# Delta-rule layers: exponentials from PSUM, one head at a time, with the negated maximum as bias

## The chip, the cores and the metric

The kernel runs on one core of a Trainium2 chip. The metric is the device time of one execution in microseconds (us), lower is better. The engines are TensorE (PE, with its weight loads PEld), VectorE (DVE), ScalarE (ACT), GpSimd (POOL) and SyncE (SP, which issues the DMAs). Each runs its own instructions in order and waits for the others on semaphores. TensorE's matmuls read SBUF and write PSUM, eight banks of 512 fp32 columns.

## What is computed

An audio tower of two layers on 16 sequences of 254 steps and 128 features: a convolutional mixer, a Mamba block, two mixtures of experts, and an attention block that holds two delta-rule layers with a feed-forward block between them. The change touches the two delta-rule layers alone:

```python
def delta_rule(q, k, v, beta):
    def step(W, inp):
        qt, kt, vt, bt = inp
        wk = jnp.einsum('bhde,bhe->bhd', W, kt)
        v_new = bt * (vt - wk)
        W = W + jnp.einsum('bhd,bhe->bhde', v_new, kt)
        return (W, jnp.einsum('bhde,bhe->bhd', W, qt))
    ...

q, k, v, beta = jnp.split(qkvb, [D, 2 * D, 3 * D], axis=-1)   # 8 heads of D = 64
q = jax.nn.softmax(q, axis=-1)
k = jax.nn.softmax(k, axis=-1)
beta = jax.nn.sigmoid(beta)
attn = delta_rule(q, k, v, beta)
```

The softmax of q and k is taken per step and head over 64 values: maximum, exponential of the difference, sum, and a product with the sum's reciprocal.

## The kernel before

`fast_weights` computes one delta-rule layer. A sequence is cut into two chunks of 127 steps (u = 0, 1), which lie on the partitions; the 8 heads of 64 lie along the free axis, so that k or q of a chunk is a tile of 127x512. Within a chunk the recurrence becomes a triangular system. Its diagonal blocks of 32 are inverted on DVE in 62 half-steps (`go_on`: a product into lane_p, L2133, and an addition into lane_x, L2126), for all heads, chunks and blocks at once, after the blocks went through DRAM by DMA to lie one per partition.

The work is a pipeline over the sequences. Stage b prepares sequence b (projections, softmax, turned copies, the triangular matrices), inverts the blocks of b - 1, and solves and applies b - 2. There are 18 stages a layer: 0 only prepares, 1 also inverts, 2 to 15 do all three (the full stages), 16 and 17 drain. Nothing but the text of the program sets the order: each engine has a function `stage` whose calls stand in the order that it runs them, and on DVE the half-steps of `go_on` stand between the other steps, so that DVE doesn't stand still.

The names and lines for one full stage, in the order of PE:
- PE projects k of both chunks, beta, and q of both chunks into PSUM banks (L1708), v (L1719), and the output of an earlier sequence (`project_out`, L1900).
- DVE takes the maximum per head (`maximum`, L2057) and subtracts it on the way from PSUM to k_rows or q_rows (`shift`, L2066). ACT replaces these by their exponential (`exp`, L1951). DVE adds them up per head (`sums`, L2072) and takes the reciprocal (`inverse_sums`, L2078). From that and beta comes kb_scale (L2084).
- POOL makes kb_first or kb_last from k_rows (L1667), then scales k_rows (L1669) and q_rows (L1673) in place by the reciprocals.
- PE turns these tiles (L1731), ACT copies them out (L1956), PE forms the triangular matrix (`sum_a`, L1746), ACT copies it to a_t (L1962), and SP sends it to DRAM (L1613) and back to lane_a (L1621). The inverse goes by SP to DRAM (L1629) and comes back as x_rows (L1637).
- For sequence b - 2, DVE transposes x_rows into x_turned (`turn_blocks`, L2100), PE forms the blocks below the diagonal (`below_blocks`, L1777), ACT copies them (`below`, L2008), and PE forms the corner blocks (`corner_blocks`, L1793). From there come the solves (L1807, L1820, L1832), with DVE's correction of rhs in between (`rest`, L2091), the state and the outputs. DVE adds a projected output to r (`add_outputs`, L2115); `corner_blocks` waits for that too, as they share a bank.
- PE multiplies k with q (`sum_qk`, L1762), and DVE masks the products (`mask_qk`, L2106), which frees the banks for the next stage's projections.

PE's order holds `project_out`, turn of kb_first, `below_blocks`, turn of k, `corner_blocks`, turn of k, turn of kb_last, and then the solves. ACT's order holds the exponentials of k (with the one of beta between them), the copy of the blocks below, the exponential of q of the first chunk, six copies, the exponential of q of the second chunk, and the other copies.

Of the kernel before, what the change touches and what calls it, by code (L numbers as in the profile page):

```python
# [29 lines left out]
C = L // 2  # L30
# [1456 lines left out]
def fast_weights(k, layer, weights, loaded, n_loaded):  # L1487
# [29 lines left out]
    with ExitStack() as ctx:  # L1517
# [3 lines left out]
        def sem(name):  # L1521
# [57 lines left out]
            "proj_k", "proj_q", "proj_v", "proj_beta", "top_k", "top_q", "shift_k", "shift_q",  # L1579
            "exp_k", "exp_q", "total_k", "total_q", "recip_k", "recip_q", "rows_k", "rows_q",  # L1580
# [101 lines left out]
        def _(pe):  # L1682
# [10 lines left out]
            def stage(b, par, prepares, inverts, substitutes):  # L1693
# [40 lines left out]
                def sum_a(u):  # L1734
# [4 lines left out]
                    if u == 0:  # L1739
                        pe.wait_ge(s["shift_q"], c + 2)  # L1740
# [173 lines left out]
                turn("k", 0, k_rows[0], TURN_K[0], "rows_k", "shift_k", c + 1)  # L1914
                corner_blocks()
                turn("k", 1, k_rows[1], TURN_K[1], "rows_k", "shift_k", c + 2)
# [25 lines left out]
        def _(act):  # L1942
            load_exp_ln(act)

            def stage(b, par, prepares, inverts, substitutes):
                c = b * 2

                def exp(name, u, rows):
                    if prepares:
                        act.wait_ge(s["shift_" + name], c + u + 1)  # L1950
                        act.activation(rows[0:C], rows[0:C], ACT.Exp).then_inc(s["exp_" + name], 1)  # L1951
# [52 lines left out]
                exp("k", 1, k_rows[1])  # L2004
                if substitutes:
# [4 lines left out]
                exp("q", 0, q_rows[0])  # L2010
# [6 lines left out]
                exp("q", 1, q_rows[1])  # L2017
# [22 lines left out]
        def _(dve):  # L2040
# [4 lines left out]
            def stage(b, par, prepares, inverts, substitutes):  # L2045
                c = b * 2
                bank_of = {"k": PROJ_K, "q": PROJ_Q}
                rows = {"k": k_rows, "q": q_rows}
# [5 lines left out]
                def maximum(n, u):  # L2054
                    if prepares:
                        dve.wait_ge(s["proj_" + n], c + u + 1)
                        dve.tensor_reduce(top[n][u][:, :, :], heads(bank[0:C, bank_of[n][u], :]), AX, ALU.max)\  # L2057
                            .then_inc(s["top_" + n], 1)

                def shift(n, u):  # L2060
                    if prepares:
                        dve.wait_ge(s["top_" + n], c + u + 1)
                        if n == "k":
                            dve.wait_ge(s["turn_k"], c)
                            dve.wait_ge(s["kb"], c)
                        dve.tensor_tensor(rows[n][u][0:C], heads(bank[0:C, bank_of[n][u], :]),  # L2066
                                          wide(top[n][u][:, :, :]), ALU.subtract).then_inc(s["shift_" + n], 1)
# [375 lines left out]
```

## Time and profile before

| | |
|---|---|
| time, median of 3 runs (lowest to highest) | 2874.54 us (2865.54 to 2876.14) |
| the profiled execution: its time, its span | 2867.19 us, 2865.4 us |
| mean granted TensorE clock, share of full | 0.888 |
| busy share of the span | PE 82%, PEld 48%, DVE 68%, ACT 43%, POOL 23% |
| one full stage at a clock of 0.90 | 33.94 us: PE 31.71, DVE 29.66, ACT 15.61, POOL 6.79 busy |

In the rows an instruction is named by engine, line, operation, and output<-inputs with their shapes (partitions x elements). A timeline gives its start and duration in us, and in brackets how long its engine was idle ahead of it and who ended that. Neighbours on one engine overlap a little, so a duration isn't the step to the next start. A line that a helper uses twice carries two tiles.

### The profile page before, as it was taken

Reading aid. Unit: us, or ns where it says so; the run is one execution under the profiler, and the core shown is the slowest. Engines: PE = TensorE matmul, PEld = TensorE weight load, DVE = VectorE, ACT = ScalarE, POOL = GpSimd, SP = SyncE. Lnnn points to the kernel's source line nnn. Section 1 sums busy time; section 2 is a strip of 40 time slices with the busy share of each in tenths; the row PEclk is TensorE's granted clock in tenths of the full one; section 3 lists DMA queues with packets and bytes.
Section 4 is the critical chain, followed back from the end, with each engine's and each line's share of the span. In section 5 each row is a group of like instructions: output and inputs, shape, how many; then the busy total and the mean of one; then the engine's idle time right before and its main releaser. Section 6 shows DMA issues by size and latency. Waiting matters only on the chain. (4 is left out here: it accounts for less than half of the span.)

```text
span 2865.4 us, 42730 instructions
## 1 busy us (share of the span) xinstructions
PE 2356.6 (82%) x15914; PEld 1378.4 (48%) x15914; DVE 1958.1 (68%) x4395; ACT 1220.0 (43%) x1981; POOL 649.2 (23%) x612
## 2 busy tenths in 40 slices
PE   5757777777766999996899899869599999986698
PEld 2232222222224444433677777654377777764443
DVE  2346888888855777765888888822588888872332
ACT  4555555555552222234444444425244444433332
POOL 0004776666640000002111112100211221110000
PEclk9887998989887999997899899879789999987699
DMA  1000000000010000000222222210022222221000
GB/s 36 0 10 1 0 0 1 0 0 0 1 45 0 1 0 0 1 28 14 51 48 48 45 50 51 46 27 0 23 47 49 52 46 46 46 46 29 1 0 30
DMA packets 280813, 65.82 MB, mean 23 GB/s; under 512 B 272968, under 2 KB 274464, under 8 KB 280224
## 3 DMA queue, kind: packets, MB, share of 16 engines
q1 hardware_dynamic: 280608, 63.09, 11.0%
q8 instruction: 128, 2.10, 0.3%
q14 instruction: 77, 0.63, 0.1%
HBM read 44.20 MB, written 18.86 MB: 22 GB/s over the span
## 5 line engine op out<-in xcount | busy, mean ns | idle before, releaser
L949 POOL TENSOR_TENSOR ma_hc<-ma_state,ma_c 128x508 f32<-128x508 f32 x256 | 298.5, 1183 | 247.3 <-DVE ma_state L1048 143.8
L2126 DVE TENSOR_TENSOR fw_lane_x<-fw_lane_x,fw_lane_p 128x126 f32<-128x126 f32 (+22 forms) x992 | 298.8, 301 | 25.7
L2133 DVE TENSOR_TENSOR fw_lane_p<-fw_lane_a,fw_lane_x 128x126 f32<-128x126 f32 (+22 forms) x992 | 271.9, 274 | 31.8 <-DMA fw_lane_a<-fw_a_dram 6.3
L838 PE MATMUL ma_ps_y<-ma_hc,const 128*128 128x508 f32 x480 | 261.6, 673 | 14.8 <-POOL ma_hc L949 5.1
L1048 DVE TENSOR_TENSOR_SCAN ma_state<-ma_da,ma_ps_dbx 128x510 f32<-128x510 f32 x176 | 214.1, 1216 | 84.9 <-ACT ma_da L921 54.1
L1148 ACT ACTIVATE ex_sig<-ex_gate,ex_gate_scaled 128x508 f32<-128x508 f32 x128 | 87.5, 683 | 271.8 <-PE ex_gate L1118 271.8
L838 PEld LDWEIGHTS ma_ps_y<-ma_hc,const 128*128 128x128 f32 x480 | 98.7, 215 | 154.2 <-issue 116.5
L1977 ACT ACTIVATE fw_u_new<-fw_p 64x512 f32<-64x512 f32 x128 | 75.6, 590 | 213.7 <-PE fw_p L1832 176.5
L1708 PE MATMUL fw_p<-fw_w,xn 128*127 128x512 f32 (+1 forms) x384 | 141.8, 514 | 29.4 <-POOL fw_x_t L1655 21.0
L1651 POOL MEMSET fw_k_rows<- 128x512 f32 x4 | 2.1, 524 | 666.0 <-POOLq L81 666.0
L1667 POOL TENSOR_TENSOR fw_kb_first<-fw_k_rows,fw_kb_scale 127x512 f32<-127x512 f32 x32 | 33.3, 1042 | 498.8 <-DVE fw_kb_scale L2084 498.8
L1109 PE MATMUL ex_total<-ex_weighted,ex_down 128*128 128x508 f32 x256 | 130.7, 592 | 10.8 <-DVE ex_weighted L1173 10.8
L1162 DVE SCALAR_TENSOR_TENSOR ex_gelu<-ex_gate,ex_bias,ex_sig 128x508 f32<-128x508 f32 x128 | 95.6, 747 | 64.1 <-ACT ex_sig L1148 64.1
L921 ACT ACTIVATE ma_da<-ma_dt,ma_a 128x508 f32<-128x508 f32 x176 | 124.1, 710 | 33.3 <-DVE ma_dt L995 33.2
L1118 PE MATMUL ex_gate<-xn,ex_gate_up 128*128 128x508 f32 x256 | 131.8, 596 | 5.1 <-PEq L81 5.1
L1122 PE MATMUL ex_up<-xn,ex_gate_up 128*128 128x508 f32 x256 | 130.8, 593 | 0.0
L1673 POOL TENSOR_TENSOR fw_q_rows<-fw_q_rows,fw_total_q 127x512 f32<-127x512 f32 x64 | 66.7, 1043 | 260.3 <-DVE fw_total_q L2078 260.1
L1042 DVE TENSOR_TENSOR ma_ps_dbx<-ma_ps_b,ma_dtx 128x508 f32<-128x508 f32 x176 | 118.4, 673 | 6.5 <-PE ma_ps_b L816 6.2
L2091 DVE TENSOR_TENSOR fw_rhs<-fw_rhs,fw_p 64x512 f32<-64x512 f32 x64 | 44.3, 692 | 102.0 <-PE fw_p L1820 101.9
L2008 ACT ACTIVATE fw_below<-fw_p 32x512 f32<-32x512 f32 x64 | 37.6, 588 | 178.8 <-PE fw_p L1777 178.5
L1951 ACT ACTIVATE fw_k_rows<-fw_k_rows 127x512 f32<-127x512 f32 x64 | 40.3, 630 | 170.8 <-DVE fw_k_rows L2066 170.8
L2305 DVE TENSOR_TENSOR ex_weighted<-ex_relu,ex_weight 128x508 f32<-128x508 f32 x64 | 43.7, 683 | 100.2 <-ACT ex_relu L2292 100.2
(316 smaller groups left out, 5228.6 us busy)
## 6 DMA issues: line engine op xcount, KB each, us to landing
fw_lane_a<-fw_a_dram SPq DMA_DIRECT2D x64, 256.0 KB, 3.8
fw_a_dram<-fw_a_t SPq DMA_DIRECT2D x128, 64.0 KB, 1.9
fw_x_dram<-fw_lane_x SPq DMA_DIRECT2D x64, 128.0 KB, 2.9
fw_x_rows<-fw_x_dram SPq DMA_DIRECT2D x128, 64.0 KB, 2.2
fw_x_t<-fw_x_dram SPq DMA_DIRECT2D x128, 64.0 KB, 2.2
x_in<-in_x SPq DMA_DIRECT2D x4, 512.0 KB
ex_gate_up<-in_gate_up SPq DMA_DIRECT2D x1, 2048.0 KB
out<-h SPq DMA_DIRECT2D x1, 2032.0 KB, 6.2
```

What stands on the lines that cost most here:

```text
L838: pe.matmul(y_sum[h][:, 0:W2], k.ident, hc[(2 * n + h) % 8][:, :], start=n <= 1 and n - 1 in (-1, *PAIRED), stop=n == DS - 1)\
L921: act.activation(decay[:, :, 1:L + 1], two(dt[u][h][:, :]), ACT.Exp, scale=a[:, h, n:n + 1]).then_inc(s["da"], 1)
L949: pool.tensor_tensor(two(hc[m % 8][:, :]), state[m % 4][:, :, 1:L + 1], two(c_kept[n % 2][:, :]), ALU.mult).then_inc(s["hc"], 1)
L1042: dve.tensor_tensor(dbx[h][:, :, 1:L + 1], two(b_all[:, 0:W2]), two(dtx[u][h][:, :]), ALU.mult).then_inc(s["dbx"], 1)
L1048: dve.tensor_tensor_scan(line(state[m % 4][:, :, :]), line(decay), line(driven), 0.0, ALU.mult, ALU.add).then_inc(s["scan"], 1)
L1109: pe.matmul(total[:, 0:W2], down[:, e, j, :], weighted[n % 2][:, :], start=False, stop=n == NHF - 1).then_inc(s["downed"], 1)
L1118: pe.matmul(gate[j][:, 0:W2], gate_up[:, e, j * H:(j + 1) * H], x, start=True, stop=True).then_inc(s["gated"], 1)
L1122: pe.matmul(up[j][:, 0:W2], gate_up[:, e, I0 + j * H:I0 + (j + 1) * H], x, start=True, stop=True).then_inc(s["upped"], 1)
L1162: dve.scalar_tensor_tensor(gelu[j][:, :], gate[j][:, 0:W2], bias[:, e, j:j + 1], sig[j][:, :], ALU.add, ALU.mult).then_inc(s["gelu"], 1)
L1708: pe.matmul(bank[0:C, bk, u * NH:u * NH + n] if name == "beta" else bank[0:C, bk, 0:n], chunk_of(b, u), w[:, at:at + n], start=True, stop= ...
L2126: dve.tensor_tensor(below, below, p, ALU.add).then_inc(inverted[j], 1)
L2133: dve.tensor_tensor(p, lane_a[1 - par][:, j:j + 1, j + 1:BLOCK].to_broadcast(shape), lane_x[1 - par][:, 0:shape[1], j:j + 1].to_broadcast( ...
```

## The change

DVE's `maximum` now writes the negated maximum and does so for all four tiles at the start of the stage. `shift` and `sums` are gone. ACT's `exp` reads the projection in PSUM itself: for each of the 8 heads one activation of 127x64, with the negated maximum as the bias pointer and an accumulator output that gives the head's sum. All four tiles are done ahead of the copy of the blocks below; until now q's stood behind it. PE waits for `exp` where it waited for `shift`, and `exp` and `maximum` take over the waits that keep the tiles of the stage before from being overwritten. On DVE the reciprocals, the add of the outputs, the transposition, the corrections of rhs and the masks get other places among the half-steps.

```diff
 def turn / sum_a on PE
-                        pe.wait_ge(s["shift_q"], c + 2)
+                        pe.wait_ge(s["exp_q"], c + 2)
...
-                turn("k", 0, k_rows[0], TURN_K[0], "rows_k", "shift_k", c + 1)
+                turn("k", 0, k_rows[0], TURN_K[0], "rows_k", "exp_k", c + 1)
...
 def exp(name, u, rows) on ACT
-                        act.wait_ge(s["shift_" + name], c + u + 1)
-                        act.activation(rows[0:C], rows[0:C], ACT.Exp).then_inc(s["exp_" + name], 1)
+                        bk = {"k": PROJ_K, "q": PROJ_Q}[name][u]
+                        act.wait_ge(s["top_" + name], c + u + 1)
+                        act.wait_ge(s["turn_" + name], max(c + u - 1, 0))
+                        act.wait_ge(s["rows_" + name], max(c + u - 1, 0))
+                        if name == "k":
+                            act.wait_ge(s["kb"], max(c + u - 1, 0))
+                            act.wait_ge(s["kb_scale"], max(c + u - 1, 0))
+                        for h in range(NH):
+                            ins = act.activation(rows[0:C, h], bank[0:C, bk, h * D:(h + 1) * D], ACT.Exp,
+                                                 bias=top[name][u][:, h, :], accum_out=total[name][u][:, h, :])
+                        ins.then_inc(s["exp_" + name], 1)
...
                 exp("k", 1, k_rows[1])
+                exp("q", 0, q_rows[0])
+                exp("q", 1, q_rows[1])
                 if substitutes:
                     act.wait_ge(s["below_sum"], batches)
...
-                exp("q", 0, q_rows[0])
                 copy_v(0)
...
 def maximum(n, u) on DVE
-                        dve.tensor_reduce(top[n][u][:, :, :], heads(bank[0:C, bank_of[n][u], :]), AX, ALU.max)\
-                            .then_inc(s["top_" + n], 1)
-                def shift(n, u):
-                def sums(n, u):
+                        dve.wait_ge(s["exp_" + n], max(c + u - 1, 0))
+                        dve.tensor_reduce(top[n][u][:, :, :], heads(bank[0:C, bank_of[n][u], :]), AX, ALU.max,
+                                          negate=True).then_inc(s["top_" + n], 1)
...
 the order of a stage on DVE
-                turn_blocks()
-                shift("q", 0)
+                go_on(8, 10)
+                turn_blocks()
+                go_on(10, 18)
...
```

ACT in a full stage, from the first exponential of k, before (numbers in names are chunks or buffers):

```order
L1951 ACTIVATE fw0_k_rows0<-fw0_k_rows0 127x512
L2002 ACTIVATE fw0_beta<-fw0_p 127x16
L1951 ACTIVATE fw0_k_rows1<-fw0_k_rows1 127x512
L2008 ACTIVATE fw0_below<-fw0_p 32x512 x2
L1951 ACTIVATE fw0_q_rows0<-fw0_q_rows0 127x512
L1971 ACTIVATE fw0_rhs0<-fw0_p 127x512
```

and after the change:

```order
L1958 ACTIVATE fw0_k_rows0,fw0_total_k0<-fw0_p,fw0_top_k0 127x64 x8
L2011 ACTIVATE fw0_beta<-fw0_p 127x16
L1958 ACTIVATE fw0_k_rows1,fw0_total_k1<-fw0_p,fw0_top_k1 127x64 x8
L1958 ACTIVATE fw0_q_rows0,fw0_total_q0<-fw0_p,fw0_top_q0 127x64 x8
L1958 ACTIVATE fw0_q_rows1,fw0_total_q1<-fw0_p,fw0_top_q1 127x64 x8
L2019 ACTIVATE fw0_below<-fw0_p 32x512 x2
L1980 ACTIVATE fw0_rhs0<-fw0_p 127x512
```

Thirty-two short activations, those of q among them, now stand ahead of the copy of the blocks below; two long ones did.

DVE in a full stage, from the scale of kb_first to the subtraction of q in the second chunk, before (r is the sum to which outputs are added):

```order
L2084 TENSOR_TENSOR fw0_kb_scale0<-fw0_total_k0,fw0_beta 127x8
L2057 TENSOR_REDUCE fw0_top_q0<-fw0_p 127x8
L2100 STREAM_TRANSPOSE fw0_x_turned<-fw0_x_rows 128x512
L2066 TENSOR_TENSOR fw0_q_rows0<-fw0_p,fw0_top_q0 127x512
L2072 TENSOR_REDUCE fw0_total_k1<-fw0_k_rows1 127x8
L2126 TENSOR_TENSOR fw0_lane_x0<-fw0_lane_x0,fw0_lane_p0 128x2x28
L2078 RECIPROCAL fw0_total_k1<-fw0_total_k1 127x8
L2133 TENSOR_TENSOR fw0_lane_p0<-fw0_lane_a0,fw0_lane_x0 128x81
L2084 TENSOR_TENSOR fw0_kb_scale1<-fw0_total_k1,fw0_beta 127x8
L2057 TENSOR_REDUCE fw0_top_q1<-fw0_p 127x8
L2115 TENSOR_TENSOR r<-fw0_p,r 128x254
L2066 TENSOR_TENSOR fw0_q_rows1<-fw0_p,fw0_top_q1 127x512
```

and after the change, from the reciprocal of k in the first chunk to the transposition:

```order
L2072 RECIPROCAL fw0_total_k0<-fw0_total_k0 127x8
L2147 RECIPROCAL fw0_beta<-fw0_beta 127x16
L2120 TENSOR_TENSOR fw0_lane_x0<-fw0_lane_x0,fw0_lane_p0 128x2x29
L2078 TENSOR_TENSOR fw0_kb_scale0<-fw0_total_k0,fw0_beta 127x8
L2109 TENSOR_TENSOR r<-fw0_p,r 128x254
L2127 TENSOR_TENSOR fw0_lane_p0<-fw0_lane_a0,fw0_lane_x0 128x56
L2072 RECIPROCAL fw0_total_k1<-fw0_total_k1 127x8
L2120 TENSOR_TENSOR fw0_lane_x0<-fw0_lane_x0,fw0_lane_p0 128x2x28
L2078 TENSOR_TENSOR fw0_kb_scale1<-fw0_total_k1,fw0_beta 127x8
L2127 TENSOR_TENSOR fw0_lane_p0<-fw0_lane_a0,fw0_lane_x0 128x81
L2120 TENSOR_TENSOR fw0_lane_x0<-fw0_lane_x0,fw0_lane_p0 128x3x27
L2094 STREAM_TRANSPOSE fw0_x_turned<-fw0_x_rows 128x512
```

The transposition stood ahead of the second chunk's sum and of the add to r; it now stands behind that chunk's reciprocal and scale and behind the add.

## Rows read from the trace of the kernel before

**Rows 1.** The page: span, busy time by engine, the chain that ended last
```profile
span 2865.4 us, 42730 instructions
PE 2356.6 (82%) x15914; PEld 1378.4 (48%) x15914; DVE 1958.1 (68%) x4395; ACT 1220.0 (43%) x1981; POOL 649.2 (23%) x612
...
PE 5%; DVE 0%; ACT 0%; issue 0%
```

**Rows 2.** Busy time by stretch: two full stages, and stage 1 from its first half-step on
```profile
core 0: us, PE busy (x) PEld busy (x) DVE busy (x) ACT busy (x) POOL busy (x), PEclk, DMA share, GB/s
1680.98:1714.92 33.94, 31.71 (x401) 25.21 (x400) 29.66 (x91) 15.61 (x27) 6.79 (x7) 0.90 0.26 48
...
1406.69:1439.47 32.78, 29.27 (x401) 22.81 (x400) 29.68 (x91) 15.27 (x27) 6.79 (x7) 1.00 0.28 50
1343.37:1372.17 28.80, 15.11 (x91) 11.86 (x92) 27.12 (x85) 7.89 (x13) 6.79 (x7) 0.63 0.13 28
```

**Rows 3.** Timeline of PE in one full stage: start, duration, instruction, [idle before]
```profile
1678.17 1.16 PE L1762 MATMUL fw_p<-fw_q_t_last,fw_kb_t 64*128 64x128 f32 x16
1679.26 4.14 PE L1708 MATMUL fw_p<-fw_w,xn 128*127 128x512 f32 x12
...
1684.10 1.88 PE L1900 MATMUL fw_p<-fw_out_t,fw_w_out 128*128 128x254 f32 x8
1686.64 0.63 PE L1731 MATMUL fw_p<-const,fw_kb_first 128*128 128x128 f32 x4 [0.66 <-POOL fw_kb_first L1667]
1687.91 1.30 PE L1777 MATMUL fw_p<-fw_x_turned,fw_a_t 32*32 32x32 f32 x64 [0.64 <-issue]
1689.14 1.11 PE L1731 MATMUL fw_p<-const,fw_k_rows 128*128 128x128 f32 x4
1690.56 1.92 PE L1793 MATMUL fw_p<-fw_x_t,fw_below 32*32 32x32 f32 x64 [0.31 <-ACT fw_below L2008]
...
1713.23 4.14 PE L1708 MATMUL fw_p<-fw_w,xn 128*127 128x512 f32 x12
```

**Rows 4.** Timeline of ACT in the same stage
```profile
1689.24 1.19 ACT L2008 ACTIVATE fw_below<-fw_p 32x512 f32<-32x512 f32 x2 [4.77 <-PE fw_p L1777]
1690.46 0.63 ACT L1951 ACTIVATE fw_q_rows<-fw_q_rows 127x512 f32<-127x512 f32 x1
```

**Rows 5.** Timeline of DVE in the same stage
```profile
1679.78 1.28 DVE L2106 TENSOR_TENSOR fw_qk<-fw_p,fw_masks 128x512 f32<-128x512 f32 x2
1680.98 0.68 DVE L2057 TENSOR_REDUCE fw_top_k<-fw_p 127x8 f32<-127x512 f32 x1
...
1687.10 0.71 DVE L2100 STREAM_TRANSPOSE fw_x_turned<-fw_x_rows 128x512 f32<-128x512 f32 x1 [1.12 <-DMA fw_x_rows<-fw_x_dram]
...
1690.00 0.41 DVE L2115 TENSOR_TENSOR r<-fw_p,r 128x254 f32<-128x254 f32 x1
...
1707.97 0.69 DVE L2091 TENSOR_TENSOR fw_rhs<-fw_rhs,fw_p 64x512 f32<-64x512 f32 x1 [0.43 <-PE fw_p L1820]
...
1713.66 0.19 DVE L2126 TENSOR_TENSOR fw_lane_x<-fw_lane_x,fw_lane_p 128x16 f32<-128x16 f32 x1
```

**Rows 6.** Groups by line of ACT: busy us, mean ns, idle before
```profile
L1962 ACT ACTIVATE fw_a_t<-fw_p 128x1024 f32<-128x1024 f32 x64 | 65.4, 1023 | 22.1 <-PE fw_p L1746 21.4
...
L1956 ACT ACTIVATE fw_kb_t<-fw_p 128x512 f32<-128x512 f32 x64 | 38.0, 594 | 1.6 <-PE fw_p L1731 0.8
...
L2002 ACT ACTIVATE fw_beta<-fw_p 127x16 f32<-127x16 f32 x32 | 5.3, 166 | 0.3 <-PE fw_p L1708 0.2
```

**Rows 7.** Timeline of ACT in the token mixer: an activation with a bias pointer
```profile
42.51 0.69 ACT L286 ACTIVATE scale<-tok_p,const 128x512 f32<-128x512 f32 x1 [0.17 <-PE tok_p L275]
43.09 2.17 ACT L290 ACTIVATE scale<-scale 128x512 f32<-128x512 f32 x4
```

**Rows 8.** Groups by line of DVE: the dearest and the cheapest of the four
```profile
L2066 DVE TENSOR_TENSOR fw_k_rows<-fw_p,fw_top_k 127x512 f32<-127x512 f32 x64 | 44.2, 691 | 0.1
...
L2066 DVE TENSOR_TENSOR fw_q_rows<-fw_p,fw_top_q 127x512 f32<-127x512 f32 x64 | 42.9, 670 | 0.3
```

More of the change, by code:

```diff
@@ L2056, in maximum, with inverse_sums @@
                         dve.wait_ge(s["proj_" + n], c + u + 1)
-                        dve.tensor_reduce(top[n][u][:, :, :], heads(bank[0:C, bank_of[n][u], :]), AX, ALU.max)\
-                            .then_inc(s["top_" + n], 1)
-                def shift(n, u):
[L2061 to L2067, printed above, removed]
-                def sums(n, u):
+                        dve.wait_ge(s["exp_" + n], max(c + u - 1, 0))
+                        dve.tensor_reduce(top[n][u][:, :, :], heads(bank[0:C, bank_of[n][u], :]), AX, ALU.max,
+                                          negate=True).then_inc(s["top_" + n], 1)
+                def inverse_sums(n, u):
                     if prepares:
                         dve.wait_ge(s["exp_" + n], c + u + 1)
-                        dve.tensor_reduce(total[n][u][:, :, :], rows[n][u][0:C], AX, ALU.add)\
-                            .then_inc(s["total_" + n], 1)
-                def inverse_sums(n, u):
-                    if prepares:
-                        dve.wait_ge(s["total_" + n], c + u + 1)
                         dve.reciprocal(total[n][u][:, :, :], total[n][u][:, :, :]).then_inc(s["recip_" + n], 1)
@@ L2138, in stage @@
                 go_on(0, 1)
-                shift("k", 0)
+                maximum("k", 1)
                 go_on(1, 2)
-                maximum("k", 1)
+                maximum("q", 0)
                 go_on(2, 3)
-                shift("k", 1)
+                maximum("q", 1)
                 go_on(3, 4)
@@ L2149, in stage @@
                 go_on(4, 5)
-                sums("k", 0)
-                go_on(5, 6)
+                inverse_sums("k", 0)
                 if prepares:
@@ L2154, in stage @@
                     dve.reciprocal(beta[:, :, :, :], beta[:, :, :, :]).then_inc(s["beta"], 1)
-                inverse_sums("k", 0)
+                go_on(5, 6)
+                scale_kb(0)
+                add_outputs()
                 go_on(6, 7)
-                scale_kb(0)
-                maximum("q", 0)
+                inverse_sums("k", 1)
+                go_on(7, 8)
+                scale_kb(1)
+                go_on(8, 10)
                 turn_blocks()
-                shift("q", 0)
-                sums("k", 1)
-                go_on(7, 8)
-                inverse_sums("k", 1)
-                go_on(8, 9)
-                scale_kb(1)
-                maximum("q", 1)
-                add_outputs()
-                shift("q", 1)
-                go_on(9, 15)
-                sums("q", 0)
-                go_on(15, 16)
+                go_on(10, 18)
                 inverse_sums("q", 0)
-                go_on(16, 24)
+                go_on(18, 22)
+                inverse_sums("q", 1)
+                go_on(22, 34)
                 rest(0)
-                go_on(24, 28)
-                sums("q", 1)
-                go_on(28, 29)
-                inverse_sums("q", 1)
-                go_on(29, 46)
+                go_on(34, 58)
                 rest(1)
-                go_on(46, 57)
+                go_on(58, 2 * BLOCK - 2)
                 mask_qk(0, 0)
-                go_on(57, 58)
                 mask_qk(0, 1)
-                go_on(58, 2 * BLOCK - 2)
                 mask_qk(1, 0)
```

8 lines of the change are left out of this document (3 added, 5 removed).

## The prediction

> **What bounds the kernel now.** I read the page first, then the busy time by stretch, then the order of each engine in one stage. On the page TensorE (PE) is busy 82% of 2865.4 us, and the chain of waits that ended last covers 5% of the span and says nothing of these layers [rows 1]; the average hides the stages, so the stretch tells more. In one full stage of the delta rule (from one maximum of k to the next, 33.94 us) PE is busy 31.71 us, VectorE (DVE) 29.66, ScalarE (ACT) 15.61, GpSimd (POOL) 6.79, at a granted clock of 0.90; a stage at a clock of 1.00 takes 32.78 us with PE busy 29.27 [rows 2]. So PE sets the length of a full stage, and DVE, which the change unloads, runs beside it. PE waits in three places near the start of the stage: 0.66 us for kb_first from POOL, 0.64 us ahead of the blocks below the diagonal, 0.31 us for the copy of those blocks by ACT, and from the corner blocks (1690.56) to the next projection (1713.23) it follows its own order [rows 3]. What the change can give is therefore bounded by about 2.2 us of waits a stage; what it can cost is any delay of what those three waits are for.
>
> ACT has room: it is idle 4.77 us ahead of the copy of the blocks below, which starts at 1689.24 because PE has just ended L1777 [rows 4]. That copy is the reader's place to watch: today the exponentials of k are done long before it and those of q after it.
>
> **DVE.** Per stage four subtractions (L2066) and four sums (L2072) go: 64 of each for k and for q over the two layers, between 670 and 691 ns one [rows 8]; two masks of 0.68 in a row take 1.28 us [rows 5], so with the overlap of neighbours some 0.6 us each, 4.8 us a stage. In a full stage that isn't on PE's path. It moves the end of the inversions: the second correction of rhs comes at 1707.97 and waits for PE; after it now stand the last 4 half-steps where 12 and two masks stood, so the last one ends near 1709.6 and not 1713.85 [rows 5], and the DMAs of the inverse start 4 us earlier. Who gains? The transposition x_turned waits 1.12 us for those DMAs [rows 5]. But now it stands behind the add of r, which needs PE's L1900 (ends 1684.10 + 1.88 = 1685.98 [rows 3]). From there the add (0.41), the reciprocal and scale for k1 and three half-steps take about 1.6 us, so it starts near 1687.6 and ends near 1688.3; today it ends at 1687.81. The DMA wait goes and a wait for the projection of r takes its place: 0.45 us a stage lost, at any price of the exponentials. The kb_first chain gains at most 0.2 us, since the maximum of q1 now stands ahead of it and needs the last projection (1679.26 + 4.14 = 1683.40 [rows 3]), and that gain is swallowed by the wait for x_turned. The negated maximum is the same reduction and costs nothing more. Moving PE's waits from shift to exp costs nothing: the rows that are turned come through POOL, later than the exponentials.
>
> **ACT.** One exponential of 127x512 took 0.63 us, four a stage. Now each is 8 activations of 127x64 from PSUM with a pointer bias and an accumulator output; the changed program as built also holds 1,024 ScalarE instructions of a kind that the kernel before lacks, one accumulator read for each. So a tile is 16 instructions. No row of before shows either. The activation: L286, 128x512 from PSUM with a pointer bias, starts at 42.51 and the next instruction at 43.09, a step of 0.58 us; a copy of 128x1024 takes 1023 ns and one of 128x512 594, so 0.838 ns per element [rows 6, 7]. 448 elements less: 0.58 - 0.375 = 0.205, say 0.21 us. The read, from both sides: free (0), or the smallest ACT row, 127x16 at 166 ns [rows 6], less the 0.10 by which 42.51 + 0.69 runs past 43.09 (0.06), or all of it (0.17), or all of it and the overlap lost too (0.27). A head is then 0.21, 0.27, 0.38 or 0.48 us. It can't be a gain, since instructions are added. I take 0.30, near the second, because the ACT neighbours in these rows overlap, with a little for the read's dependence on the activation. A tile is 2.4 us.
>
> The order then decides. The masks may start when PE's L1762 ends (1678.17 + 1.16 = 1679.33, against 1679.78 [rows 3, 5]), so the maximum of k0 is ready near 1681.3. Four tiles and the beta exponential (0.17): ACT reaches the copy of the blocks below at 1681.3 + 4 x 2.4 + 0.17 = 1691.07; today 1689.24 [rows 4]. So it starts **1.83 us later**, PE's corner blocks with it, and nothing behind makes it up: the copies after it are back to back and PE then runs without a long wait. That q's exponentials (0.63 us at 1690.46 [rows 4], and one more behind it) leave the place behind the copy frees ACT where nobody waits for it. The copy is late only by what exceeds a tile price of 1.94 us, 0.24 us a head. From there each 0.01 us a head costs 0.32 us a stage.
>
> The Trainium skill, VectorE: DVE Perf Modes, section on the TRN2 errata, speaks against this change: ScalarE pays a fixed cost per instruction, 172 cycles from PSUM, and small tiles pay it each time, so one should tile at 512 elements or more. By it a pair would be (236 + 173) / 1.2 GHz = 0.34 us, the copy 3.1 us late, and the time 2963 us (estimate from that page). The rows on 16 and 512 elements agree that most of a short ACT instruction is fixed [rows 6].
>
> **Clock.** A full stage at 0.90 has 2.44 us more PE busy than one at 1.00 [rows 2], and the slow matmuls follow the waits (four turns take 0.63 us at 1686.64 and 1.11 at 1689.14 [rows 3]). A longer wait there may lengthen the slow stretch: between 0 and half of that 2.44, I take 0.4 us a stage.
>
> **Filling.** Stage 0 hands its blocks to the DMA about 2 us later (four tiles ahead of the turned copies, against 0.63 each). Stage 1 is DVE's: from its first half-step to the next stage it is busy 27.12 of 28.80 us [rows 2], and loses about 4 of the 4.8 us. Together -2 us a layer.
>
> **The sum.** There are 14 full stages in each of two layers: 28 x (1.83 + 0.40) = 62, less 4: +58 us on the profiled execution's 2867.19 us (span 2865.4): **2925 us**. That execution is 7 us under the median of 2874.54 and close to the fastest run; the forecast is +2% on either.
>
> **Rivals.**
> - *The pair doesn't overlap* (0.38 us a head or more). For: the read needs the activation's result. Against: neighbours overlap in every row here. The tile is 3.04 us, the copy starts at 1693.63, 4.4 us late; with 0.8 for the clock 28 x 5.2 - 4 = +142, 3009 us. At 0.48: 7.6 us late, 1.2 for the clock, 3109 us.
> - *The accumulator read is free or nearly so* (0.25 us or less). Then the copy is never late, and only x_turned's 0.45 us stays: 28 x 0.45 - 4 = +9, 2876 us: no change. For: the floor of 0.21. Against: the extra 1,024 instructions.
> - *Faster: the low clock goes.* The place is the start of the stage, PE's waits for kb_first and x_turned. If DVE, 4.8 us lighter, and the earlier DMAs let PE run through there, the stage falls to the 32.78 us of clock 1.00, -1.16: 28 x -1.16 - 4 = -37, 2830 us. It decides in this direction only if x_turned ends by about 1687.2, so if the add of r doesn't hold it, and a head costs under 0.24 us. For: stages at 1.00 exist in the trace. Against: L1900's end, which no edit moves.
>
> **How the numbers follow.** 0.45 for the forecast (0.26 to 0.33 us a head), 0.25 for the pair that doesn't overlap, 0.19 for the free read, 0.11 for the low clock gone. The range leaves out the last and the dear end of the first rival (above 0.42 us a head: 5.6 us late and 1.2 for the clock, 3055): from a free read with a little of the clock's gain, 2858, to 3055. About 0.5% (14 us) is what a measurement of this kernel can tell from no change: slower 0.70, the same 0.19, faster 0.11.
>
> **What would show it.** The step from one head's activation to the next (0.30); the start of the copy of the blocks below against PE's end of L1777, with PE's wait ahead of L1793 naming that copy and lasting about 2 us; a stage of 36 us; DVE's busy time lower by 256 x 0.68 = 174 us; x_turned behind the add of r, with no DMA wait. It is wrong if PE doesn't wait ahead of L1793 for that copy, or if the step is far from 0.30.

## The result, and the profile after

The changed kernel takes 2926.8 us, median of 4 runs (2922.31 to 2928.28), beside 2870.04 us for the kernel before in 4 runs (2860.95 to 2876.14). The ratio is 1.0197, 95% interval 1.0176 to 1.0217: 2% slower. The prediction was 2925 us. The profiled execution took 2928.28 us, 61 us more than that of before; +58 was predicted.

The page of the changed kernel:

```profile
span 2926.3 us, 44650 instructions
...
PE 2397.9 (82%) x15914; PEld 1412.7 (48%) x15914; DVE 1858.4 (64%) x4139; ACT 1450.2 (50%) x3901; POOL 648.7 (22%) x612
```

Against [rows 1], DVE is 99.7 us less busy, ACT 230.2 us more, and PE 41.3 us more although it runs the same 15914 matmuls: PE has become slower, not only later.

Busy time by stretch: the 13 full stages of layer 1 that follow one another, then two single stages and stage 1 of the changed kernel:

```profile
1373.17:1846.20 473.03, 422.89 (x5193) 337.20 (x5193) 345.77 (x1066) 296.24 (x1131) 88.09 (x91) 0.87 0.25 45
1700.30:1736.97 36.67, 32.94 (x401) 26.36 (x400) 26.59 (x83) 22.79 (x87) 6.78 (x7) 0.86 0.25 45
1664.70:1700.30 35.60, 31.73 (x401) 25.15 (x400) 26.62 (x84) 22.79 (x87) 6.78 (x7) 0.90 0.26 47
1342.20:1373.20 31.00, 16.10 (x100) 11.41 (x99) 25.39 (x80) 14.93 (x73) 6.78 (x7) 0.68 0.23 50
```

and the same 13 stages, and stage 1, of the kernel before:

```profile
1372.17:1817.20 445.03, 410.48 (x5194) 325.19 (x5193) 385.90 (x1170) 202.61 (x351) 88.24 (x91) 0.90 0.26 48
1339.50:1372.20 32.70, 17.67 (x100) 12.87 (x99) 27.84 (x88) 7.89 (x13) 6.79 (x7) 0.67 0.17 41
```

A full stage went from 445.03 / 13 = 34.23 us to 473.03 / 13 = 36.39, by 2.15 us. (422.89 - 410.48) / 13 = 0.95 us of this is PE busy longer for the same matmuls, the granted clock being 0.87 where it was 0.90; the other 1.20 us is PE waiting. In layer 2 the same mean goes from 34.25 to 36.47. 28 stages make 60 us, so the full stages hold the whole loss.

Where PE waits, by its timeline in one stage of the changed kernel (answers to [rows 3]):

```profile
1698.98 4.14 PE L1708 MATMUL fw_p<-fw_w,xn 128*127 128x512 f32 x12
...
1703.82 1.88 PE L1900 MATMUL fw_p<-fw_out_t,fw_w_out 128*128 128x254 f32 x8
1705.90 0.63 PE L1731 MATMUL fw_p<-const,fw_kb_first 128*128 128x128 f32 x4 [0.20 <-POOL fw_kb_first L1667]
1709.15 1.92 PE L1777 MATMUL fw_p<-fw_x_turned,fw_a_t 32*32 32x32 f32 x64 [2.63 <-issue]
...
1712.40 1.92 PE L1793 MATMUL fw_p<-fw_x_t,fw_below 32*32 32x32 f32 x64 [0.28 <-issue]
```

PE waits 2.63 us ahead of L1777 (0.64 before), 0.28 ahead of L1793 (0.31), and 0.20 for kb_first (0.66). Over the 13 stages the means are 2.59 (0.83), 0.31 (0.49) and 0.33 (0.66). The corner blocks start 1712.40 - 1698.98 = 13.42 us after the first projection; before it was 1690.56 - 1679.26 = 11.30. Of these 2.12 us, 1.50 are the three waits and 0.62 is L1777 itself, 1.92 us long where it took 1.30.

That isn't where the prediction put the wait. L1777 waits for x_turned; the timeline of DVE in the same stage (answers to [rows 5]):

```profile
1705.73 0.42 DVE L2109 TENSOR_TENSOR r<-fw_p,r 128x254 f32<-128x254 f32 x1 [1.10 <-PE fw_p L1900]
1706.07 0.76 DVE L2127 TENSOR_TENSOR fw_lane_p<-fw_lane_a,fw_lane_x 128x56 f32<-128x56 f32 x1
...
1706.86 0.22 DVE L2120 TENSOR_TENSOR fw_lane_x<-fw_lane_x,fw_lane_p 128x56 f32<-128x56 f32 x1
...
1707.13 0.24 DVE L2127 TENSOR_TENSOR fw_lane_p<-fw_lane_a,fw_lane_x 128x81 f32<-128x81 f32 x1
1707.40 1.03 DVE L2120 TENSOR_TENSOR fw_lane_x<-fw_lane_x,fw_lane_p 128x81 f32<-128x81 f32 x1
1708.36 0.70 DVE L2094 STREAM_TRANSPOSE fw_x_turned<-fw_x_rows 128x512 f32<-128x512 f32 x1
```

x_turned ends at 1709.06, and L1777 starts at 1709.15. As forecast it stands behind the add of r and no DMA holds it, but four half-steps stand between, and two of them take 0.76 and 1.03 us where their neighbours of the same width take 0.22 and 0.24. These two end within 0.1 us behind the end of an instruction of POOL:

```profile
1705.71 1.04 POOL L1669 TENSOR_TENSOR fw_k_rows<-fw_k_rows,fw_total_k 127x512 f32<-127x512 f32 x1
1707.29 1.04 POOL L1667 TENSOR_TENSOR fw_kb_last<-fw_k_rows,fw_kb_scale 127x512 f32<-127x512 f32 x1 [0.54 <-DVE fw_kb_scale L2078]
```

And ACT, which the prediction named (answers to [rows 4]):

```profile
1701.01 0.31 ACT L1958 ACTIVATE fw_k_rows<-fw_p,fw_top_k 127x64 f32<-127x64 f32 x1 [2.42 <-DVE fw_top_k L2066]
1701.22 0.19 ACT L1958 ACTIVATION_READ_ACCUMULATOR fw_k_rows<-fw_p,fw_top_k 127x1 f32 x1
1701.32 0.30 ACT L1958 ACTIVATE fw_k_rows<-fw_p,fw_top_k 127x64 f32<-127x64 f32 x1
...
1703.34 0.22 ACT L2011 ACTIVATE fw_beta<-fw_p 127x16 f32<-127x16 f32 x1
...
1710.24 0.41 ACT L1958 ACTIVATION_READ_ACCUMULATOR fw_q_rows<-fw_p,fw_top_q 127x1 f32 x1
1711.11 1.19 ACT L2019 ACTIVATE fw_below<-fw_p 32x512 f32<-32x512 f32 x2 [0.46 <-PE fw_p L1777]
```

Eight heads take 1703.34 - 1701.01 = 2.33 us, 0.291 a head. ACT is through with the exponentials at 1710.65 and then idle for 0.46 us: the copy of the blocks below waits for L1777, by half a microsecond only. It starts 1711.11 - 1698.98 = 12.13 us after the first projection; before it was 1689.24 - 1679.26 = 9.98. Two causes stand behind one another here, and the trace of the changed kernel can't say what either would cost alone.

### The profile page after: what moved, and what is told of

Read it like the earlier page. It is cut to its first block and busy times, and to the rows that moved or that the text cites. A ratio compares the mean times of both kernels' runs of the same rounds, so it can differ in the third digit from the quotient of the medians.

```text
span 2926.3 us, 44650 instructions
## 1 busy us (share of the span) xinstructions
PE 2397.9 (82%) x15914; PEld 1412.7 (48%) x15914; DVE 1858.4 (64%) x4139; ACT 1450.2 (50%) x3901; POOL 648.7 (22%) x612
## 5 line engine op out<-in xcount | busy, mean ns | idle before, releaser
L2120 DVE TENSOR_TENSOR fw_lane_x<-fw_lane_x,fw_lane_p 128x126 f32<-128x126 f32 (+22 forms) x992 | 320.3, 323 | 30.0
L2127 DVE TENSOR_TENSOR fw_lane_p<-fw_lane_a,fw_lane_x 128x126 f32<-128x126 f32 (+22 forms) x992 | 281.9, 284 | 31.7 <-DMA fw_lane_a<-fw_a_dram 6.2
L1958 ACT ACTIVATE fw_k_rows<-fw_p,fw_top_k 127x64 f32<-127x64 f32 x512 | 153.7, 350 | 113.1 <-DVE fw_top_k L2066 113.1
L1667 POOL TENSOR_TENSOR fw_kb_first<-fw_k_rows,fw_kb_scale 127x512 f32<-127x512 f32 x32 | 33.3, 1042 | 755.2 <-DVE fw_kb_scale L2078 755.2
L1958 ACT ACTIVATE fw_q_rows<-fw_p,fw_top_q 127x64 f32<-127x64 f32 x512 | 154.8, 457 | 0.0
L1958 ACT ACTIVATION_READ_ACCUMULATOR fw_q_rows<-fw_p,fw_top_q 127x1 f32 x512 | 151.1, 352 | 0.0
L2100 DVE TENSOR_TENSOR fw_qk<-fw_p,fw_masks 128x512 f32<-128x512 f32 x128 | 82.1, 685 | 87.2 <-PE fw_p L1762 86.4
L1958 ACT ACTIVATION_READ_ACCUMULATOR fw_k_rows<-fw_p,fw_top_k 127x1 f32 x512 | 125.0, 244 | 0.0
```

Source lines behind the costliest of these rows:

```text
L1958: ins = act.activation(rows[0:C, h], bank[0:C, bk, h * D:(h + 1) * D], ACT.Exp, bias=top[name][u][:, h, :], accum_out=total[name][u][:, h, :])
L2120: dve.tensor_tensor(below, below, p, ALU.add).then_inc(inverted[j], 1)
L2127: dve.tensor_tensor(p, lane_a[1 - par][:, j:j + 1, j + 1:BLOCK].to_broadcast(shape), lane_x[1 - par][:, 0:shape[1], j:j + 1].to_broadcast( ...
```

## The experiments

The diffs are against the changed kernel, where the text doesn't say otherwise. The kernel before, run beside these runs, took between 2864.66 and 2870.04 us, so ratios compare better than times where two runs lie close.

| run | median us | ratio to before, 95% interval |
|---|---|---|
| the changed kernel | 2926.8 | 1.0197 (1.0176 to 1.0217) |
| turn_early | 2907.08 | 1.0146 (1.0119 to 1.0173) |
| no_read | 2922.45 | 1.0187 (1.0163 to 1.0211) |
| no_read_turn_early | 2920.35 | 1.0177 (1.0151 to 1.0203) |
| k_only | 2956.03 | 1.0300 (1.0274 to 1.0326) |
| half_steps_behind | 2912.09 | 1.0170 (1.0153 to 1.0187) |
| no_read_turn_rest | 2814.97 | 0.9843 (0.9811 to 0.9876) |
| k_only_rest | 2855.94 | 0.9969 (0.9956 to 0.9982) |
| k_only_rest_q1 | 2906.22 | 1.0154 (1.0132 to 1.0175) |
| turn_rest | 2950.11 | 1.0295 (1.0261 to 1.0329) |
| k_only_late_steps | 2841.01 | 0.9914 (0.9882 to 0.9946) |

**turn_early: x_turned ahead of the add of r.**

```diff
                 scale_kb(0)
+                turn_blocks()
                 add_outputs()
...
-                go_on(8, 10)
-                turn_blocks()
-                go_on(10, 18)
+                go_on(8, 18)
```

> The changed kernel with one move on VectorE: the transposition x_turned right behind the scale of kb_first, ahead of the add of r. In the changed kernel x_turned ends 3.36 us after PE's L1900, and the copy of the blocks below starts 0.46 us after ScalarE's last accumulator read. Theory A (ScalarE's exponentials hold the copy, as predicted): the copy can only start 0.46 us sooner, 28 x 0.46 = 13 us, about 2914 us; PE's wait of 2.63 us ahead of L1777 becomes one ahead of L1793 of about 2 us. Theory B (x_turned alone holds PE): the wait goes, 28 x 2.2 = 62 us, about 2865 us. Theory C (neither, the clock or the fill): 2927 us.

2907.08 us, near the 2914 of theory A. PE's timeline in a full stage:

```profile
1701.57 1.88 PE L1900 MATMUL fw_p<-fw_out_t,fw_w_out 128*128 128x254 f32 x8
...
1704.22 1.20 PE L1777 MATMUL fw_p<-fw_x_turned,fw_a_t 32*32 32x32 f32 x64
1705.35 0.66 PE L1731 MATMUL fw_p<-const,fw_k_rows 128*128 128x128 f32 x4
1709.74 1.92 PE L1793 MATMUL fw_p<-fw_x_t,fw_below 32*32 32x32 f32 x64 [3.74 <-issue]
```

and ACT's:

```profile
1708.02 0.41 ACT L1958 ACTIVATION_READ_ACCUMULATOR fw_q_rows<-fw_p,fw_top_q 127x1 f32 x1
1708.45 1.19 ACT L2019 ACTIVATE fw_below<-fw_p 32x512 f32<-32x512 f32 x2
```

The wait ahead of L1777 is gone, and one of 3.74 us stands ahead of L1793. That is more than the 2 us that were expected, as PE also comes to it sooner: L1777 and the turn of k take 1.20 and 0.66 us where they took 1.92 and 1.11. ACT's copy of the blocks below now starts at 1708.45, right behind the last accumulator read, and ends at 1709.64. With the other cause away, L1793 starts 1709.74 - 1703.45 = 6.29 us after the end of L1900; before the change it was 1690.56 - 1685.98 = 4.58. The delay that ACT alone sets is therefore 1.71 us.

**no_read: no accumulator output.**

```diff
-                                                 bias=top[name][u][:, h, :], accum_out=total[name][u][:, h, :])
+                                                 bias=top[name][u][:, h, :])
...
-                        dve.reciprocal(total[n][u][:, :, :], total[n][u][:, :, :]).then_inc(s["recip_" + n], 1)
+                        dve.reciprocal(total[n][u][:, :, :], some[:, :, :]).then_inc(s["recip_" + n], 1)
```

> The changed kernel without the accumulator output: the sums are not computed and the reciprocals are taken of a constant. Step of a head: theory A 0.20 us where it was 0.29 with the read, so ScalarE is done 32 x 0.09 = 2.9 us sooner. Its time by theory A alone: the copy of the blocks below comes about 2 us sooner, 28 x 2 = 56, about 2870 us. Theory B (x_turned holds PE's L1777 whatever ScalarE does): the copy still starts when L1777 ends, 2927 us. If both hold within half a microsecond of one another: between 2914 and 2927 us.

This kernel leaves the sums out and takes the reciprocals of a constant (`some`). It takes 2922.45 us, which can't be told from the changed kernel. ACT's timeline:

```profile
1701.27 1.75 ACT L1960 ACTIVATE fw_k_rows<-fw_p,fw_top_k 127x64 f32<-127x64 f32 x8 [2.42 <-DVE fw_top_k L2068]
1702.86 0.24 ACT L2013 ACTIVATE fw_beta<-fw_p 127x16 f32<-127x16 f32 x1
...
1711.12 1.19 ACT L2021 ACTIVATE fw_below<-fw_p 32x512 f32<-32x512 f32 x2 [3.10 <-PE fw_p L1779]
```

Eight heads take 1702.86 - 1701.27 = 1.59 us, 0.199 a head, so a read costs 0.291 - 0.199 = 0.092. ACT is done some 3 us sooner and spends them waiting: with x_turned where the changed kernel has it, a faster ACT gains nothing.

**no_read_turn_early: both edits.** The two diffs above together.

> Both edits: no accumulator output (sums not computed, reciprocals of a constant) and x_turned ahead of the add of r. If both causes hold the stage, each hiding the other, this is worth far more than the two alone: L1777 right behind the turn of kb_first, the copy of the blocks below at its end, PE's corner blocks about 3.3 us sooner than in the changed kernel, 28 x 3.3 = 92, about 2835 us. If ScalarE alone: as without the read, 2870 us. If x_turned alone: as with the move, 2865 us.

2920.35 us where 2835 was expected: both known causes are away, and nothing is gained. PE's timeline:

```profile
1707.82 1.20 PE L1795 MATMUL fw_p<-fw_x_t,fw_below 32*32 32x32 f32 x64 [0.80 <-issue]
...
1718.12 1.94 PE L1834 MATMUL fw_p<-fw_rhs,fw_x_t 128*64 128x64 f32 x16 [3.75 <-DVE fw_rhs L2087]
```

The wait ahead of the corner blocks is 0.80 us where it was 3.74 with the read: 2.94 us for 32 reads, 0.092 each, as measured by the step. But PE now waits 3.75 us for the first correction of rhs, on DVE:

```profile
1717.29 0.69 DVE L2087 TENSOR_TENSOR fw_rhs<-fw_rhs,fw_p 64x512 f32<-64x512 f32 x1
```

Its input is ready at 1713.28, when L1822 ends, yet the correction starts at 1717.29: the new order has it behind half-step 34, and DVE gets there no sooner. The kernel before has the two corrections behind half-steps 24 and 46; the change moved them to 34 and 58. A third cause was hidden behind the other two.

**k_only: the change for k, the old way for q.** q is subtracted on DVE, takes one exponential of 127x512 and is added up on DVE.

```diff
...
                 scale_kb(0)
-                add_outputs()
-                go_on(6, 7)
-                inverse_sums("k", 1)
-                go_on(7, 8)
+                turn_blocks()
+                shift_q(0)
+                inverse_sums("k", 1)
+                go_on(6, 7)
                 scale_kb(1)
-                go_on(8, 10)
-                turn_blocks()
-                go_on(10, 18)
+                shift_q(1)
+                add_outputs()
+                go_on(7, 14)
+                sums_q(0)
+                go_on(14, 18)
                 inverse_sums("q", 0)
-                go_on(18, 22)
+                go_on(18, 20)
+                sums_q(1)
+                go_on(20, 22)
```

> The change for k alone: q is again subtracted on VectorE, takes one long exponential and is added up on VectorE; x_turned stands right behind the scale of kb_first. ScalarE has then 2 x 2.33 + 0.17 + 2 x 0.63 = 6.1 us ahead of the copy of the blocks below where the changed kernel has 9.6. Theory A with the price of x_turned's place: neither holds PE any more, its waits ahead of L1731, L1777 and L1793 fall to about 0.5 us in all where the kernel before has 1.6, so about 2840 us, faster than both. If short activations slow the stage in another way (clock, ScalarE's later copies): not under 2870 us.

2956.03 us where 2840 was expected, the slowest of all, for the same reason as the run before it:

```profile
1728.41 1.20 PE L1793 MATMUL fw_p<-fw_x_t,fw_below 32*32 32x32 f32 x64 [1.24 <-issue]
...
1739.46 1.94 PE L1832 MATMUL fw_p<-fw_rhs,fw_x_t 128*64 128x64 f32 x16 [4.50 <-DVE fw_rhs L2104]
```

The waits at the start of the stage are down to 1.24 us ahead of L1793, and the wait for the correction is 4.50 us, more than in the run without reads. DVE has the subtractions and sums of q ahead of it again, which fits.

**half_steps_behind: the half-steps between the add of r and x_turned put behind x_turned.**

```diff
                 add_outputs()
-                go_on(6, 7)
                 inverse_sums("k", 1)
-                go_on(7, 8)
                 scale_kb(1)
-                go_on(8, 10)
                 turn_blocks()
-                go_on(10, 18)
+                go_on(6, 18)
```

> The changed kernel with the four half-steps between the add of r and x_turned put behind x_turned; the add of r stays ahead of it. If those half-steps, two of which took 0.76 and 1.03 us beside GpSimd, made x_turned late, it ends about 1.4 us after PE's L1900 where the changed kernel has 3.36, PE's wait ahead of L1777 falls under 0.8 us, and the copy of the blocks below waits for ScalarE's last read, as with x_turned ahead of the add: 2907 us. If it is the add of r that holds x_turned, as the prediction named it, the wait ahead of L1777 stays near 2 us and the time near 2927 us.

2912.09 us; its interval overlaps that of the changed kernel, so the rows of PE must decide:

```profile
1709.70 1.88 PE L1900 MATMUL fw_p<-fw_out_t,fw_w_out 128*128 128x254 f32 x8
...
1713.38 1.20 PE L1777 MATMUL fw_p<-fw_x_turned,fw_a_t 32*32 32x32 f32 x64 [0.97 <-issue]
...
1717.84 1.92 PE L1793 MATMUL fw_p<-fw_x_t,fw_below 32*32 32x32 f32 x64 [2.67 <-issue]
```

L1777 starts 1.80 us after L1900's end (1711.58), where it was 3.45 in the changed kernel, 1.93 before, and 1704.22 - 1703.45 = 0.77 in turn_early. So of the 2.68 us by which the new place of x_turned delays L1777, the half-steps make 1.65, and the add of r with the reciprocal and the scale behind it 1.03. Neither reaches L1793, as ACT's delay covers both: it starts 1717.84 - 1711.58 = 6.26 us after L1900's end, beside 6.29 in turn_early. The wait of 0.97 is a little over the 0.8 that was expected, and the copy again starts right behind ACT's last read.

**no_read_turn_rest: the third cause away too.** The first correction goes back to its place in the kernel before, on top of no_read_turn_early.

```diff
-                go_on(22, 34)
+                go_on(22, 24)
                 rest(0)
-                go_on(34, 58)
+                go_on(24, 58)
```

> The run without the accumulator output and with x_turned early, and in addition the first correction of rhs behind half-step 24 of VectorE's order where it stood behind half-step 34. Without this the wait for it ahead of L1832 took 3.75 us a stage. If that place is the third cause hidden behind the other two, that wait goes and a stage falls from 36.4 to about 33 us: 2920 - 28 x 3.2 = about 2830 us. If the wait only moves to the next correction or to the copies: 2900 us or more.

2814.97 us, 105 us under the same kernel with the correction at half-step 34, and 8 of the 13 stages of either layer run at a granted clock of 1.00, as this one does:

```profile
1670.20:1702.30 32.10, 29.00 (x401) 22.79 (x400) 26.89 (x83) 19.51 (x55) 6.78 (x7) 1.00 0.30 53
```

With three causes away the stage falls below that of the kernel before. x_turned with the read wasn't enough (no_read_turn_early), nor is x_turned with the correction (turn_rest, below); the read and the correction without x_turned were not run. It is no kernel to use, as it leaves the sums out.

**k_only_rest: the same move in the hybrid.** The diff is the one above, applied to k_only.

> The change for k alone, x_turned early, and the first correction of rhs behind half-step 24. Its wait of 4.50 us ahead of L1832 goes; what stays is 1.24 us ahead of L1793, since the exponential of q in the second chunk waits for VectorE's subtraction. 2956 - 28 x 4.2 = about 2840 us, faster than the kernel before. If the subtractions and sums of q delay VectorE's later half-steps so that the second correction or the inverse comes late: about 2870 us or more.

2855.94 us, 100 us under k_only and 0.3% under the kernel before; 2840 was expected. What PE still waits for:

```profile
1660.91 1.92 PE L1793 MATMUL fw_p<-fw_x_t,fw_below 32*32 32x32 f32 x64 [1.24 <-issue]
...
1681.27 1.12 PE L1832 MATMUL fw_p<-fw_rhs,fw_x_t 128*64 128x64 f32 x16 [1.13 <-DVE fw_rhs L2104]
```

The wait of 1.13 us is for the second correction, behind half-step 58, the next in the row. This is one of the slower stages: they take between 33.3 and 35.3 us, 34.10 in the mean.

**k_only_rest_q1: the second exponential of q in its old place.** The diff is against k_only_rest; the sum and the reciprocal behind this exponential move with it.

```diff
-                exp("q", 1, q_rows[1])
...
                 corner(2, "corner_lower")
+                exp("q", 1, q_rows[1])
...
-                go_on(18, 20)
-                sums_q(1)
-                go_on(20, 22)
-                inverse_sums("q", 1)
+                go_on(18, 22)
                 go_on(22, 24)
                 rest(0)
-                go_on(24, 58)
+                go_on(24, 28)
+                sums_q(1)
+                go_on(28, 29)
+                inverse_sums("q", 1)
+                go_on(29, 58)
```

> As the run before it, with the exponential of q in the second chunk in its old place behind the copies of the corner blocks, so that the copy of the blocks below starts when PE's L1777 ends. The wait ahead of L1793 falls from 1.24 to about 0.6 us: 28 x 0.6 = 17 us under the run before it, about 2823 us. If PE's first triangular matrix then waits for that exponential (they share banks): the same or slower than the run before it.

2906.22 us, 50 us slower than the run before it. The wait ahead of L1793 fell to 0.75 us as expected, and others came:

```profile
1711.40 1.16 PE L1746 MATMUL fw_p<-fw_k_t_first,fw_kb_t 64*128 64x128 f32 x16 [0.49 <-issue]
...
1727.05 1.74 PE L1832 MATMUL fw_p<-fw_rhs,fw_x_t 128*64 128x64 f32 x16 [2.61 <-DVE fw_rhs L2104]
```

The wait for the banks that q's exponential frees is small, 0.49 us. The wait for the second correction grew from 1.13 to 2.61: PE came to it sooner, and DVE, still busy with its half-steps, didn't. Behind that wait PE ran slower, and the solve took 1.74 us instead of 1.12. Over the 13 stages of layer 1 a stage is 1.82 us longer than in k_only_rest; some 0.75 of this is more waiting, and the rest is PE busy longer for the same matmuls, at a granted clock of 0.93 where k_only_rest had 0.96.

**turn_rest: x_turned early and the correction early, the reads kept.** The diffs of turn_early and of the correction's move.

> The changed kernel with x_turned ahead of the add of r and the first correction of rhs behind half-step 24, the accumulator output kept. With both of VectorE's holders gone ScalarE alone sets the start of the copy of the blocks below, as the prediction put it: 0.29 us a head where the same program without the read took 0.20 and 2815 us. By the prediction's slope of 0.32 us a stage for each 0.01 us a head: 2815 + 28 x 32 x 0.09 = 2896 us, and no gain over x_turned early alone (2907 us, the wait for the correction was nought there). If the read costs nothing of itself and it was the correction that held: about 2830 us.

2950.11 us: not the 2896 that ACT alone would give, but 43 us more than turn_early, which wasn't foreseen. PE, at the end of one stage and the start of the next:

```profile
1702.70 1.12 PE L1832 MATMUL fw_p<-fw_rhs,fw_x_t 128*64 128x64 f32 x16 [1.14 <-DVE fw_rhs L2085]
...
1719.93 1.92 PE L1793 MATMUL fw_p<-fw_x_t,fw_below 32*32 32x32 f32 x64 [3.72 <-issue]
```

and DVE:

```profile
1728.35 0.69 DVE L2085 TENSOR_TENSOR fw_rhs<-fw_rhs,fw_p 64x512 f32<-64x512 f32 x1 [5.48 <-PE fw_p L1820]
```

The copy of the blocks below is held by ACT exactly as in turn_early (3.72 and 3.74 us). Since ACT delays PE, PE's L1820 comes late, and DVE now stands in front of the early correction for 5.48 us with its half-steps queued behind; those push the second correction, for which PE waits 1.14 us a stage where turn_early has no such wait. The place behind half-step 34 suits a late PE, the place behind 24 an early one.

**k_only_late_steps: the hybrid's next two waits.** The diff is against k_only_rest.

```diff
                 shift_q(0)
+                shift_q(1)
                 inverse_sums("k", 1)
...
-                shift_q(1)
...
-                go_on(24, 58)
+                go_on(24, 50)
                 rest(1)
-                go_on(58, 2 * BLOCK - 2)
+                go_on(50, 2 * BLOCK - 2)
```

> The change for k alone with x_turned early and the first correction behind half-step 24, and in addition both subtractions of q ahead of the reciprocal of k in the second chunk, and the second correction of rhs behind half-step 50 where it stood behind 58. Without this PE waited 1.24 us ahead of L1793 (the exponential of q, held by VectorE's subtraction) and 1.13 us ahead of the second L1832 (the second correction). If these are what is left: 0.6 and 1.1 us a stage less, 2856 - 28 x 1.7 = about 2808 us, faster than both kernels. If other waits take their place: 2840 to 2860 us.

2841.01 us, 0.9% under the kernel before and nearly 3% under the changed kernel: the fastest version here that computes everything. It missed 2808 and fell on the edge of the 2840 to 2860 that were expected if other waits took the place of these two. The 13 stages of layer 1, from the profile, take 431.90 us where they took 445.03 before the change:

```profile
1372.10:1804.00 431.90, 390.32 (x5194) 305.33 (x5193) 370.89 (x1117) 246.96 (x741) 88.19 (x91) 0.96 0.27 49
```

PE is 20.2 us less busy in them than before (410.48), at a clock of 0.96. The wait for the second correction is gone, and the one ahead of L1793 is 0.75 us. In their place PE waits for the first correction, behind half-step 24:

```profile
1691.95 1.12 PE L1832 MATMUL fw_p<-fw_rhs,fw_x_t 128*64 128x64 f32 x16 [1.53 <-DVE fw_rhs L2104]
```

This wait is 1.36 us in the mean of the 13 stages, where k_only_rest has 0.49.

## Why the prediction came out, and which of its steps did not

- **The price of a head: right.** 0.30 us was taken, 0.291 measured, and a tile is 2.33 us instead of 2.4. Its two parts: the activation alone 0.199 (0.21 predicted), the read 0.092 (0.09 taken). That the read came so close is luck in part, as the rows bounded it by 0 and 0.27 only. This also decides two rivals: the read isn't free, and the pair doesn't cost the 0.38 us of the one without overlap. The estimate of 0.34 us for the pair from The Trainium skill, VectorE: DVE Perf Modes, section on the TRN2 errata, is above the trace, which decides. For the activation alone the figures of the Trainium skill give an estimate of (172 + 64) / 1.2 GHz = 0.197 us, and the 0.199 measured agrees; the estimate for the pair was off where it priced the read like an activation, at 0.144 us beside 0.092. The direction of the rule agrees too: eight heads cost 1.59 us without the reads, and one instruction over the whole tile, from SBUF, 0.63.
- **When ACT is ready: right.** Predicted 1691.07 - 1679.26 = 11.81 us after the first projection starts, measured 1710.65 - 1698.98 = 11.67. turn_early shows the 1.83 us that were predicted for this delay as 1.71.
- **Where PE waits: wrong.** The prediction said about 2 us ahead of L1793 for ACT's copy, and that it would be wrong if that wait didn't show. It doesn't: 0.28 us there, 2.63 ahead of L1777. By its own sign this step was wrong. What failed is the term of x_turned. It was to end 1688.3 - 1685.98 = 2.3 us after L1900 and so to cost 0.45 us, less than ACT's delay; it ends 1709.06 - 1705.70 = 3.36 after it, and holds PE longer than ACT does. The prediction counted three half-steps where the order listed ahead of it has four, but that matters little: two of them are lengthened beside POOL by (0.76 - 0.22) + (1.03 - 0.24) = 1.33 us, and without this x_turned would have ended 2.03 us after L1900. The prediction gave every half-step its usual duration, though the trace of before holds one of 81 columns that takes 0.78 us beside POOL:

```profile
1690.93 0.78 DVE L2126 TENSOR_TENSOR fw_lane_x<-fw_lane_x,fw_lane_p 128x81 f32<-128x81 f32 x1
```

  The add of r, which it named as the new holder, is the smaller part (half_steps_behind: 1.03 us with the reciprocal and the scale that follow it, against 1.65 for the half-steps). So x_turned hid the ACT cause by 0.46 us, and the time was nearly the same because the two lie so close.
- **The sum: 2.23 us a stage predicted, 2.15 measured, by terms that missed in opposite directions.** That they cancel is luck. Waiting grew by 1.20 and not 1.83 us, partly because kb_first's wait fell by 0.46 in the stage shown (0.33 in the mean) where 0.2 at most was said, and wasn't swallowed; PE running slower cost 0.95 and not 0.40, as the wait now stands ahead of L1777 and that instruction too runs slowly (1.92 us; 1.30 before, 1.20 in turn_early).
- **DVE: -99.7 us and not -174.** The 174 counted whole durations; with overlap, at the prediction's own 0.6 us each, 256 instructions are 154. And half-steps became dearer, as they took the places beside POOL that instructions of the softmax had held: 184 of them begin while one of POOL's runs, 122 did before. Groups by line, after:

```profile
L2120 DVE TENSOR_TENSOR fw_lane_x<-fw_lane_x,fw_lane_p 128x126 f32<-128x126 f32 (+22 forms) x992 | 320.3, 323 | 30.0
L2127 DVE TENSOR_TENSOR fw_lane_p<-fw_lane_a,fw_lane_x 128x126 f32<-128x126 f32 (+22 forms) x992 | 281.9, 284 | 31.7 <-DMA fw_lane_a<-fw_a_dram 6.2
```

and before:

```profile
L2126 DVE TENSOR_TENSOR fw_lane_x<-fw_lane_x,fw_lane_p 128x126 f32<-128x126 f32 (+22 forms) x992 | 298.8, 301 | 25.7
L2133 DVE TENSOR_TENSOR fw_lane_p<-fw_lane_a,fw_lane_x 128x126 f32<-128x126 f32 (+22 forms) x992 | 271.9, 274 | 31.8 <-DMA fw_lane_a<-fw_a_dram 6.3
```

  That is 31.5 us given back. The rest is overlap that went with the softmax's instructions: counting of each instruction only what its predecessor on DVE doesn't cover, the half-steps take 42 us more than before, the maxima 6, the scales of kb 4 and the others 3, against 155 us that went.
- **The tail of DVE's stage: right, with a miscount.** Behind the second correction stood 16 half-steps and not 12 in the kernel before [rows 5], but the inversions end about 4 us earlier, as was said: 3.7 us ahead of the next stage's first projection and not 0.6 behind its start. x_turned waits for no DMA any more.
- **Filling: wrong, and small.** Stage 1 gained 1.7 us (32.70 to 31.00) and not 4, and stage 0 lost 2.5 (18.84 to 21.37) where about 2 was said: together 0.8 us lost a layer, not 2 gained.
- **The faster rival** named two conditions: x_turned not held, and a head under 0.24 us. no_read_turn_early meets both and is still slow; with the third, the correction's place, a stage is 32.1 us at clock 1.00, where the rival spoke of 32.78, and the time 2815 us (2830 predicted for it). The mechanism was real, and one condition was missing: the forecast, too, had PE run without a long wait behind the corner blocks, and in no_read_turn_early PE waits 3.75 us there.

## What to carry to other kernels

Where every engine runs a fixed order, work taken off one engine may gain nothing until the steps that others wait for are placed anew, and there can be several of them one behind the other: here x_turned, ACT's copy and the correction of rhs, of which the first two each hid the next. So before crediting or charging one wait, work out when each input of the waiting instruction is ready, and of the next two; and remove causes together, since removing one of two that lie half a microsecond apart shows little (here 20 us and 4 of 57). A move that pays when its producer is early can cost when the producer is late, because everything queued behind it waits too: the correction behind half-step 24 gained 105 us without the reads and lost 43 with them.

## What the runs showed of the hardware

A short DVE instruction with both inputs in SBUF that begins while a POOL instruction runs lasts until that one is over. Half-steps of 0.22 to 0.24 us took 0.76 and 1.03; all 122 half-steps of the kernel before and all 184 of the changed one that begin so end 0.07 to 0.18 us behind the POOL instruction. In stage 1 the scale of 8 elements a row took 1.03 us where 0.17 is usual:

```profile
1350.19 1.03 DVE L2078 TENSOR_TENSOR fw_kb_scale<-fw_total_k,fw_beta 127x8 f32<-127x8 f32 x1
```

POOL's L1669 beside it runs from 1350.15 to 1351.19. Instructions with at most one input in SBUF aren't lengthened: the add of r, with one input in PSUM, took 0.42 us beside POOL's L1669, and the transposition 0.70 beside the L1669 that starts at 1708.29. The Trainium skill, SBUF — State Buffer, section "Who interferes with whom", states this rule: a DVE instruction with two SBUF inputs contends with a POOL instruction that reads SBUF, one with at most one such input, outside the two-port modes, doesn't. These rows agree with it, and the rows of before, where half-steps took 0.78 us in the same company, would have let the prediction use it. An order on DVE that puts instructions with a PSUM operand beside POOL's work should be cheaper than one that puts half-steps there; this was not tried by itself.

An accumulator output on ACT is an instruction of its own here, and costs 0.092 us for each activation, by the step of the heads and by PE's wait alike.
